# Edge phase of a graph layer: the second and third gather of a quad wait for products of the quad behind the replaced one

## The chip, the cores and the metric

The kernel runs on one core of a Trainium2 chip. The metric is device microseconds of that core, smaller is better. The core's engines appear in the profile as PE (TensorE's matmuls), PEld (its weight loads), DVE (VectorE), ACT (ScalarE), POOL (GpSimd) and SP (SyncE, which here only issues DMAs).

## The reference

A graph attention layer and a mixture of experts, each on layer-normed rows and added to its input. There are 3125 nodes with 256 features, 50000 edges sorted by their target `dst`, 4 heads of 64, 64 relations, 16 experts.

```python
enh = node_features + 0.1 * query_emb[None, :]
Q, K, V = (enh @ Wq + bq), (enh @ Wk + bk), (enh @ Wv + bv)        # each reshaped to (N, H, D)
mod_k  = K[src] + 0.2 * rel_w[edge_relations][:, None, :]
scores = einsum('ehd,ehd->eh', Q[dst], mod_k) / D ** 0.5
ex     = exp(scores - segment_max(scores, dst)[dst])
w      = ex / segment_sum(ex, dst)[dst]
agg    = segment_sum(w[:, :, None] * V[src], dst)
out    = where(deg > 0, agg, V).reshape(N, H * D) @ Wo + bo        # + row, layer norm, gamma, beta
```

The second layer routes each row to its best two of 16 experts (`silu(x w1) * (x w2)`, then `w3`) and adds the weighted results. The change lies in the first layer, in the work on the edges.

## The kernel before

The kernel has three parts, in order: the projections of all 25 node tiles (128 rows each), whose K and V rows are stored together, V first, in a table in HBM (`kv_table`, 2 KB a row); the edge phase; and then the output projection, the routing and the experts.

The edge phase handles the edges in 440 steps of 128 edges. Two steps are a pair (220 pairs), four steps a quad (110 quads, index g), two quads an octet (55). Eight quads make a chunk, in which the softmax is set right across segment borders.

**The ring.** POOL fetches the V and K rows of a quad with four indirect DMAs (`gather(g)`, L626 to L631), one for each step u, 128 rows of 2 KB each. They land in `ring`, which has 19 places used in turn and one unit more. `place(g)` is 5 g mod 19; V of quad g takes unit `place(g)`, K the next one. As 4 x 5 = 20 is 1 mod 19, V of quad g falls on the K rows of quad g - 4, and its K on the V rows of quad g - 15. So `gather(g)` waits for `a_red` of quad g - 4 (VectorE has reduced its scores, K is done with) and for `b_wv` of quad g - 15 (ScalarE has weighed its V rows). After these two waits all four DMAs are issued one behind the other. POOL does nothing else in the phase, in the order of g.

**VectorE's order** is written out by hand (L985 to L1024). For octet o, with quads 2o and 2o + 1:

- `add_relation(2o)` (L873) adds the relation to the gathered K; it waits for the quad's four gathers (`got`); then the one-hot of the relations (L863)
- `multiply(4o)` (L879), the product of K and Q of the first pair of quad 2o, counted by `a_prod`; `take_sums` (L891)
- `add_relation(2o + 1)`, `multiply(4o + 1)`, `take_sums`; once in a chunk the running maxima (L900 to L915)
- `reduce(2o)` (L885), counted by `a_red`; `multiply(4o + 2)`, `take_sums`, `multiply(4o + 3)`, the one-hot of the nodes (L858), `reduce(2o + 1)`, `take_sums`

`multiply(p)` waits for TensorE's query rows of pair p (`a_q`); `take_sums` waits for TensorE's sums of a pair 26 pairs behind (`b_mm`).

**TensorE**, per pair: query rows by one-hot (`queries`, L1730, three pairs ahead of the products), sums of weighted V rows by one-hot (`sums`, L1770); per octet the relations (L1739) and the turning of one-hots (L1745). **ScalarE** copies turned one-hots (`take_hot`, L1494) and weighs V rows (`weigh_lane`, L1500). **SP** loads rows of node and relation indices for each octet (L1285, L1289).

`Count.wait(eng, n)` (L117) issues nothing if n is negative, and else one wait for the semaphore to reach n + 1.

Of the kernel before, what the change touches and what calls it, by code (L numbers as in the profile page):

```python
# [49 lines left out]
DEPTH = 4  # L50
# [94 lines left out]
def build(nc, A, out):  # L145
    ctx = ExitStack()
    with ctx:
# [6 lines left out]
        def sem(name):  # L154
            return ctx.enter_context(nc.semaphore(name))
# [16 lines left out]
        def place(g):  # L172
            return g * STRIDE % PLACES
# [147 lines left out]
        def eb(name, shape, dt=F32):  # L321
# [145 lines left out]
        a_hot, a_typ, a_q, a_rel, a_add, a_prod, a_red = (  # L467
            Count(sem(n)) for n in ("a_hot", "a_typ", "a_q", "a_rel", "a_add", "a_prod", "a_red"))
# [107 lines left out]
        def _(pool):  # L576
# [49 lines left out]
            def gather(g):  # L626
                a_red.wait(pool, g - DEPTH)
                b_wv.wait(pool, 2 * (g + DEPTH - PLACES) + 1)
                for u in range(4):
                    pool.indirect_dma_start(ring[:, u, place(g) * D:(place(g) + 2) * D], None, kv_table,  # L630
                                            bass.IndirectOffsetOnAxis(ap=src_idx[:, 4 * g + u:4 * g + u + 1], axis=0)).then_inc(got[g % 4], 16)  # L631

            for g in range(DEPTH - 1):
                gather(g)
            pool.wait_ge(s_pe, 4)
            gather(DEPTH - 1)
            for g in range(DEPTH, QUADS):
                gather(g)
# [1341 lines left out]
```

## Time and profile before

| | |
|---|---|
| time, median of 3 | 1401.45 us (1399.32 to 1406.04) |
| the profiled execution | 1405.1 us, span 1403.3 us |
| mean granted clock of TensorE | 0.863 |
| busy in the span | PE 1091 us, DVE 895, POOL 728, ACT 666 |
| costliest group of POOL | L630, the gathers: 440 x 0.96 us = 423 us busy, 379 us idle before them |
| bytes moved | 215.8 MB, of these 132.7 MB by POOL's queue |

The span is the time from the first to the last instruction of one profiled execution. "Busy" counts an instruction's own time, not its wait. The idle time ahead of an instruction is put down to what released it: a line of another engine, a DMA, "issue" where the engine waited for nothing that the profile shows, or "remote" (in the chain of waits: "another core or an unknown queue") where the releaser isn't known.

### The profile page before, as it was taken

Reading aid. Unit: us, or ns where it says so; the run is one execution under the profiler, and the core shown is the slowest. Engines: PE = TensorE matmul, PEld = TensorE weight load, DVE = VectorE, ACT = ScalarE, POOL = GpSimd, SP = SyncE. Lnnn points to the kernel's source line nnn. Section 1 sums busy time; section 2 is a strip of 40 time slices with the busy share of each in tenths; the row PEclk is TensorE's granted clock in tenths of the full one; section 3 lists DMA queues with packets and bytes.
Section 4 is the critical chain, followed back from the end, with each engine's and each line's share of the span. In section 5 each row is a group of like instructions: output and inputs, shape, how many; then the busy total and the mean of one; then the engine's idle time right before and its main releaser. Section 6 shows DMA issues by size and latency. Waiting matters only on the chain.

```text
span 1403.3 us, 23897 instructions
## 1 busy us (share of the span) xinstructions
PE 1091.3 (78%) x7032; PEld 856.5 (61%) x7033; DVE 894.6 (64%) x1856; ACT 665.9 (47%) x2365; POOL 728.0 (52%) x714
## 2 busy tenths in 40 slices
PE   8977655776657766676766767799689999999996
PEld 3444334554545544454445545566479999989996
DVE  4666756777667765766767768889954444343442
ACT  5522346666566665666656657756621111111110
POOL 5454555544555545554465545466245555454663
PEclk9987788878787787778887878999589999999999
DMA  6265566655656556555665656701745444655332
GB/s 209 93 192 182 172 196 193 188 167 167 212 175 199 161 163 212 166 171 158 188 204 180 182 164 194 241 1 65 244 117 138 88 95 91 183 137 125 55 50 30
DMA packets 112993, 215.77 MB, mean 154 GB/s; under 512 B 19403, under 2 KB 57211, under 8 KB 112891
## 3 DMA queue, kind: packets, MB, share of 16 engines
q0 software_dynamic: 47488, 132.68, 34.1%
q1 hardware_dynamic: 59973, 80.16, 17.9%
q10 hardware_dynamic: 5430, 1.73, 0.6%
q8 instruction: 45, 0.74, 0.2%
q14 instruction: 57, 0.47, 0.1%
HBM read 191.96 MB, written 22.54 MB: 153 GB/s over the span
## 4 chain that ended last, share of the span: by engine, by line
PE 36%; ACT 16%; another core or an unknown queue 13%; DVE 11%; issue 11%; DMA 9%; DVEq 1%; SPq 0%; POOL 0%; POOLq 0%; ACTq 0%; PEldq 0%
ACT wv L1500 12%; DMA out<-room,slot_i 8%; PE qe_ps L1918 8%; PE qe_ps L1730 5%; PE bank L1927 5%; PE bank L1770 4%; PE bank L1918 3%; PE qe_ps L1770 2%; ACT hotf L1494 1%; DVE ring L879 1%; PE qe_ps L1835 1%; PE qe_ps L1648 1%; PE bank L1745 1%; PE bank L1648 1%
## 5 line engine op out<-in xcount | busy, mean ns | idle before, releaser
L630 POOL DMA_INDIRECT ring<-kv_table,src_idx x440 | 423.3, 962 | 379.2 <-DVE score L885 253.1
L1500 ACT ACTIVATE wv<-ring,wgt 128x64 f32<-128x64 f32 x1628 | 407.6, 339 | 75.0 <-remote 71.3
L1730 PE MATMUL qe_ps<-q,hot_t 128*128 x1320 | 229.7, 310 | 141.1 <-issue 102.1
L1730 PEld LDWEIGHTS qe_ps<-q,hot_t 128*128 128x128 bf16 x1320 | 131.4, 108 | 207.7 <-issue 180.1
L1770 PE MATMUL bank<-wv,hotf 128*128 128x260 f32 x588 | 195.5, 457 | 46.3 <-issue 40.1
L695 POOL DMA_INDIRECT out<-room,slot_i x64 | 126.4, 1974 | 155.2 <-DMA out<-room,slot_i 71.9
L1918 PEld LDWEIGHTS qe_ps<-xg_t,ring 128*128 128x128 f32 x1536 | 182.8, 193 | 11.3 <-issue 7.3
L1918 PE MATMUL qe_ps<-xg_t,ring 128*128 128x128 f32 x1536 | 183.8, 277 | 6.7 <-DVE ring L1231 6.0
L1619 ACT ACTIVATE act<-qe_ps 128x512 f32<-128x512 f32 x64 | 38.2, 597 | 302.4 <-PE qe_ps L1918 152.1
L879 DVE TENSOR_TENSOR ring<-ring,qe_ps 128x512 f32<-128x512 f32 x220 | 148.9, 678 | 41.9 <-remote 34.7
L1770 PEld LDWEIGHTS bank<-wv,hotf 128*128 128x128 f32 x588 | 125.1, 231 | 74.4 <-issue 47.5
L873 DVE TENSOR_TENSOR ring<-ring,bank 128x1024 f32<-128x1024 f32 x110 | 133.2, 1211 | 25.6 <-remote 17.2
L1494 ACT ACTIVATE hotf<-bank 128x512 f32<-128x512 bf16 x110 | 60.8, 593 | 178.1 <-remote 138.9
L885 DVE TENSOR_REDUCE score<-ring 128x16 f32<-128x1024 f32 x110 | 133.3, 1212 | 0.2
L1927 PE MATMUL bank<-ring 128*128 x512 | 121.0, 379 | 0.0
L891 DVE TENSOR_TENSOR acc<-acc,bank 128x260 f32 x147 | 61.3, 417 | 82.8 <-remote 79.8
L1770 PE MATMUL qe_ps<-wv,hotf 128*128 128x260 f32 x292 | 98.7, 462 | 11.7 <-issue 9.0
L1231 DVE COPY ring<-ring 128x2048 f32 x64 | 78.9, 1234 | 43.0 <-issue 37.8
L1927 PEld LDWEIGHTS bank<-ring 128*128 128x128 f32 x512 | 92.3, 190 | 10.1 <-issue 0.2
L689 POOL DMA_INDIRECT ring<-x_table,slot_i x64 | 72.8, 1137 | 34.1 <-issue 17.4
L1770 PEld LDWEIGHTS qe_ps<-wv,hotf 128*128 128x128 f32 x292 | 63.1, 235 | 26.0 <-issue 13.4
L1252 DVE TENSOR_TENSOR ring<-act,qe_ps 128x512 f32<-128x512 f32 x32 | 22.0, 687 | 73.5 <-ACT act L1619 68.5
(339 smaller groups left out, 1505.5 us busy)
## 6 DMA issues: line engine op xcount, KB each, us to landing
ring<-in_w SPq DMA_DIRECT2D x48, 512.0 KB, 6.4
t_row<-t_rows SPq DMA_DIRECT2D x55, 256.0 KB
d_row<-d_rows SPq DMA_DIRECT2D x55, 256.0 KB
ring<-kv_table,src_idx POOLq DMA_INDIRECT x440
kv_table<-ring SPq DMA_DIRECT2D x25, 256.0 KB, 2.0
out<-acc SPq DMA_DIRECT2D x26, 128.0 KB, 1.7
x_table<-ring SPq DMA_DIRECT2D x26, 128.0 KB, 1.8
ring<-in_x SPq DMA_DIRECT2D x12, 256.0 KB, 8.8
```

The source lines that it names most:

```text
L630: pool.indirect_dma_start(ring[:, u, place(g) * D:(place(g) + 2) * D], None, kv_table, bass.IndirectOffsetOnAxis(ap=src_idx[:, 4 * g + u:4 ...
L695: pool.indirect_dma_start(out, bass.IndirectOffsetOnAxis(ap=slot_i[:, b:b + 1], axis=0), y_st[:, b % YB, :], None, compute_op=ALU.add).the ...
L873: v.tensor_tensor(k, k, rel_ps[:, at:at + 4 * HD].rearrange("p (u d) -> p u d", u=4).unsqueeze(2).to_broadcast([P, 4, H, HD]), ALU.add).th ...
L879: v.tensor_tensor(k, k, q_ps[p % AHEAD].rearrange("p (u c) -> p u c", u=2), ALU.mult).then_inc(a_prod.sem, 1)
L885: v.tensor_reduce(s, by_head(k_rows(g)), AX.X, ALU.add).then_inc(a_red.sem, 1)
L1231: v.tensor_copy(w_block[:, b % 2, :], w[:, 0:2 * KC * HID]).then_inc(f_cw.sem, 1)
L1494: act.activation(hotf[:, g % HF_N, :, :], turn_ps.bitcast(BF16)[:, at:at + 4 * P].rearrange("p (u c) -> p u c", u=4), ACT.Copy).then_inc(b ...
L1500: ins = act.activation(wv[:, g % WV_N, u, h, 0:HD], v_rows(g)[:, u, h * HD:(h + 1) * HD], ACT.Copy, scale=w[:, col:col + 1])
L1730: ins = pe.matmul(q_ps[p % AHEAD][:, u * D:(u + 1) * D], hot_t[:, p // 4 % HB_N, hot_cols(p, u)], tile_of(q3, q_tiles[p % 4])[:, k * D:(k ...
L1770: ins = pe.matmul(task_bank(("sum", p))[:, 0:H * HB], hotf[:, g % HF_N, u, :], wv[:, g % WV_N, u, :, :].rearrange("p h d -> p (h d)"), sta ...
L1918: ins = pe.matmul(bank[1 + 2 * m + i][:, h * P:(h + 1) * P], w_block[:, i, at:at + P], xg_t[:, i, c * P:(c + 1) * P], start=(c == 0), stop ...
L1927: ins = pe.matmul(bank[6 + i][:, 0:D], hid_t[:, i, c * P:(c + 1) * P], w[:, at:at + D], start=(c == 0), stop=(c == HC - 1))
```

## The change

Inside the loop over the four gathers of a quad, POOL gets a wait ahead of the second gather (u = 1) and another ahead of the third (u = 2). For quad g the first is for product 2 (g - 4) + 2, the first product of quad g - 3; the second is for product 2 (g - 4) + 3, that quad's second product. The fourth gather stands behind the third in POOL's order and has no wait of its own. Quads 0 to 3 have no new wait. The waits of before stay.

```diff
                 a_red.wait(pool, g - DEPTH)
                 b_wv.wait(pool, 2 * (g + DEPTH - PLACES) + 1)
                 for u in range(4):
+                    if u in (1, 2):
+                        a_prod.wait(pool, 2 * (g - DEPTH) + 1 + u if g >= DEPTH else -1)
                     pool.indirect_dma_start(ring[:, u, place(g) * D:(place(g) + 2) * D], None, kv_table,
                                             bass.IndirectOffsetOnAxis(ap=src_idx[:, 4 * g + u:4 * g + u + 1], axis=0)).then_inc(got[g % 4], 16)
```

## Rows read from the trace of the kernel before

**Rows 1.** The page's head: the span of the profiled execution.

```profile
span 1403.3 us, 23897 instructions
```

**Rows 2.** Windows, the edge phase: length, busy us (instructions) by engine, clock, DMA share, GB/s.

```profile
92.00:895.00 803.00, 543.68 (x3498) 393.75 (x3498) 559.99 (x1025) 479.91 (x1887) 417.81 (x435) 0.80 0.59 182
```

**Rows 3.** Waits in 92 to 895 us: us in total, times, longest.

```profile
POOL ring L630 <- DVE score L885: 253.1, 52, 9.7
...
ACT hotf L1494 <- remote: 138.9, 24, 8.6
```

**Rows 4.** The chain of waits in order of time: start us, us, what.

```profile
89.70 4.04 another core or an unknown queue
...
805.73 4.97 another core or an unknown queue
```

**Rows 5.** Timeline of PE, 492 to 500 us: start, us, instruction [idle before, releaser].

```profile
494.19 0.38 PE L1770 MATMUL bank<-wv,hotf 128*128 128x260 f32 x1 [1.04 <-issue]
...
496.33 0.38 PE L1770 MATMUL bank<-wv,hotf 128*128 128x260 f32 x1 [1.03 <-issue]
...
499.92 0.37 PE L1730 MATMUL qe_ps<-q,hot_t 128*128 x1 [0.33 <-issue]
```

**Rows 6.** Windows outside and in slow spells of PE (PE, PEld, DVE, ACT, POOL).

```profile
479.40:492.80 13.40, 13.40 (x93) 10.97 (x93) 13.23 (x22) 11.47 (x47) 7.54 (x8) 0.79 0.50 158
492.80:499.90 7.10, 2.13 (x7) 0.84 (x6) 1.41 (x3) 1.60 (x7) 4.14 (x5) 0.92 0.86 271
499.90:511.20 11.30, 10.78 (x78) 8.43 (x78) 11.14 (x17) 8.95 (x36) 5.73 (x6) 0.75 0.41 119
511.20:515.40 4.20, 0.97 (x12) 0.32 (x7) 0.44 (x2) 0.00 (x0) 1.95 (x3) 1.00 0.96 316
...
738.30:747.20 8.90, 8.23 (x64) 6.62 (x64) 8.87 (x14) 8.72 (x36) 4.92 (x6) 0.84 0.47 136
...
680.10:690.50 10.40, 9.20 (x72) 7.17 (x72) 10.11 (x16) 8.94 (x36) 6.11 (x7) 0.86 0.51 136
```

**Rows 7.** Timeline of POOL: the gathers that begin or end a burst.

```profile
482.36 0.95 POOL L630 DMA_INDIRECT ring<-kv_table,src_idx  x1 [5.23 <-DVE score L885]
...
497.21 0.95 POOL L630 DMA_INDIRECT ring<-kv_table,src_idx  x1 [0.30 <-issue]
503.94 0.94 POOL L630 DMA_INDIRECT ring<-kv_table,src_idx  x1 [5.79 <-DVE score L885]
...
509.06 0.95 POOL L630 DMA_INDIRECT ring<-kv_table,src_idx  x1 [0.30 <-issue]
...
521.76 0.94 POOL L630 DMA_INDIRECT ring<-kv_table,src_idx  x1 [8.00 <-DVE score L885]
...
682.57 0.94 POOL L630 DMA_INDIRECT ring<-kv_table,src_idx  x1 [4.13 <-DVE score L885]
...
740.75 0.95 POOL L630 DMA_INDIRECT ring<-kv_table,src_idx  x1 [4.27 <-DVE score L885]
```

**Rows 8.** Windows: two slices of 2 us at the end of a burst.

```profile
498.00:500.00 2.00, 0.54 (x3) 0.26 (x3) 0.00 (x0) 0.00 (x0) 0.16 (x1) 0.69 1.06 400
502.00:504.00 2.00, 2.00 (x22) 1.48 (x21) 2.00 (x4) 2.00 (x10) 0.06 (x1) 0.50 0.00 0
```

**Rows 9.** Timeline of DVE, 490 to 511 us: reductions (L885), products (L879), an addition (L873).

```profile
490.44 1.21 DVE L885 TENSOR_REDUCE score<-ring 128x16 f32<-128x1024 f32 x1
...
495.64 0.69 DVE L879 TENSOR_TENSOR ring<-ring,qe_ps 128x512 f32<-128x512 f32 x1 [2.12 <-remote]
...
501.53 0.68 DVE L879 TENSOR_TENSOR ring<-ring,qe_ps 128x512 f32<-128x512 f32 x1
...
502.46 1.21 DVE L885 TENSOR_REDUCE score<-ring 128x16 f32<-128x1024 f32 x1
...
509.50 1.21 DVE L873 TENSOR_TENSOR ring<-ring,bank 128x1024 f32<-128x1024 f32 x1
```

**Rows 10.** Line 873 by itself: what its engine waited for (us, times).

```profile
  DMA ring<-kv_table,src_idx: 8.4, 2
```

## The prediction

> **What bounds the kernel now.** I read the windows first. The edge phase, from 92 to 895 us, is 803 of the 1403.3 us of the span, and the change touches nothing outside it [rows 1, 2]. No engine is busy for more than 70% of it (VectorE 560 us, TensorE 544, ScalarE 480, POOL 418), so some wait that recurs is the bound. The waits view says where: POOL stands 253.1 us, in 52 breaks, until VectorE has reduced the scores of a quad; ScalarE's copy of turned one-hots stands 138.9 us for a releaser that the trace doesn't name [rows 3]. The chain of waits has the same nameless entry, in 31 pieces of 2 us and more, together 180 us; the first and the last are shown [rows 4].
>
> The timeline of TensorE shows what hides behind that name. From 492.8 us on it issues a matmul or a weight load only every 0.7 us (or twice that, where a load lies between), though none of them waits for a semaphore ("issue") [rows 5]. In the window 492.8 to 499.9 that makes 7 + 6 = 13 instructions, against 93 + 93 = 186 in the 13.4 us before it; VectorE is busy 1.4 of these 7.1 us, and so POOL gets no further quads free [rows 6]. I call this a collapse. POOL's timeline sets it in its place: POOL issues twelve gathers from 482.36 to 497.21, one each 1.25 us, then stands 5.79 us, starts again at 503.94, and after eight gathers stands 8.00 us [rows 7]. TensorE is back to its pace at 499.92 [rows 5], 2.7 us after the start of the last gather, when the gathers' bytes have nearly all arrived: the two slices from 498 and from 502 us move 400 and 0 GB/s [rows 8]. The next collapse, 511.2 to 515.4 [rows 6], repeats it: it starts late in the burst of eight and ends soon after its last gather. So the phase swings: a burst of gathers, a collapse in the last part of the burst, a break, the next burst. What ends last in each swing is the end of the burst, and then VectorE's way to the reduction that frees the next quad.
>
> **The change, part by part.** Nothing is removed. 106 quads (5th to 110th) get two waits each on POOL, ahead of their second and third gather, for the first and the second product of the quad behind the replaced one. Queued behind them on POOL are the rest of the quad and all later gathers; VectorE's addition of the relations, later ScalarE's weighing, wait for those.
>
> The wait instructions: in the burst from 503.94 the fifth gather, at 509.06, stands behind two waits of today that are met already, and the gap before it is the same 0.30 us as inside a quad [rows 7]. So a met wait costs 0. If that cover went, 212 waits of some hundredths would come out of POOL's 253 us of standing [rows 3], a few us at most.
>
> What is held: the last quad of the burst shown was freed by the reduction that ends at 491.65 (490.44 + 1.21), and its gathers started 1.25 us apart, the last at 497.21. The two products that the new waits want end at 496.33 and 502.21 [rows 9]. So the second gather starts at 496.3 and not at 494.7, the third at 502.2 and not at 496.0, the fourth at 503.5. Setting all gathers beside all products of the trace in this way, the third gather is held in 47 of 106 quads, mostly the last quad of a burst; inside a burst POOL is behind VectorE and the waits are met.
>
> What that gives: up to two gathers, 2.5 us of traffic, no longer fall into a collapse. But they are only moved to the front of the next burst, so what counts is when that starts. It starts when the second product ends, 502.21, and not when the reduction behind it ends, 503.67: 1.46 us earlier [rows 9]. So a break of 5.5 us gets about 1.5 us shorter, with as many gathers per burst, if TensorE gets as far as before.
>
> What it takes back: TensorE gets less far after a short break. Breaks of 5.23 and 5.79 us [rows 7] lie in stretches with 186 and 156 loads and matmuls between two collapses, mean 171 at 5.51 us; breaks of 4.13 and 4.27 us in stretches with 72 + 72 = 144 and 64 + 64 = 128, mean 136 at 4.20 [rows 6, 7]. That is 27 instructions less for 1 us less of break. A break of 4.0 us then leaves 171 - 40 = 131.
>
> The sum: a gather takes (3498 + 3498) / 435 = 16.1 loads and matmuls [rows 2], and the two collapses shown still issue 13 and 19, mean 16 [rows 6]. A swing before has (171 + 16) / 16.1 = 11.6 gathers and takes 1.25 us for each, plus the break less the usual 0.30: 1.25 + 5.2 / 11.6 = 1.70 us per gather. After: (131 + 16) / 16.1 = 9.1 gathers, 1.25 + 3.7 / 9.1 = 1.66 us. The difference, 0.04 us, holds for the two swings in three whose break isn't the long one (8.00 us, in which the chunk's scores pass from engine to engine [rows 7]): 440 x 2/3 = 293 gathers, 12 us. The price of a shorter break is the unknown; its ends are: no loss at all, 1.25 + 3.7 / 11.6 = 1.57, which gives 293 x 0.13 = 38 us (57 if the long breaks shrink too); and the steepest pair of rows, 186 at 5.23 against 128 at 4.27, 60 instructions per us, so 171 - 90 = 81, 6.0 gathers and 1.87 us: 293 x 0.17 = 50 us lost. I take the slope of the means, since the short breaks in the rows are of the size that is expected.
>
> TensorE's clock: after the collapse it is granted 0.50 (the 1.2 GHz level) in the slice from 502 us, and VectorE is busy for all of that slice [rows 8], so a cold TensorE costs nothing there. I count 0 for it.
>
> **The rivals.**
> *Slower: more collapses.* If the steep pair is right, the shorter break starts TensorE's next stretch with so little that the swings get short, and each pays its 2.7 us of tail anew. It decides from 35 instructions per us on (then 118 are left, 8.3 gathers, and both swings take 1.70 us per gather), not far above my 27. For it: the two pairs of rows scatter widely. Against: the pair 156 at 5.79 and 144 at 4.13 gives only 7. Time: 1401 + 50 = 1451 at the steep end, some 1425 half way.
> A late gather pulls the same way: in the example the fourth starts at 503.5, and traffic was over within 4.8 us of the last issue (497.21 to 502) [rows 7, 8], so it lands by 508.3, 1.2 us ahead of the addition at 509.50 [rows 9] that needs it. VectorE waited for gathers 8.4 us in all, twice [rows 10]. I count 0; 1 us in each of the 33 odd quads among the 47 would be 33 us.
>
> *Same: the collapse has nothing to do with the gathers' bytes.* The 0.7 us don't change between 494 and 499 us [rows 5], whatever the traffic does. If the collapse came from TensorE's own stream, holding two gathers would neither shorten nor delay it: 1401 us. Against it: the two collapses have a DMA share of 0.86 and 0.96, the quick stretches 0.41 to 0.51 [rows 6].
> The Trainium skill's page "SBUF — State Buffer", section "Who interferes with whom", states that "DMA never contends with a compute engine" and that TensorE never waits for another user of SBUF. By that rule gathers can't hold TensorE and the time stays at 1401; the windows named in the sentence before it speak for some other meeting place than SBUF, which no row here shows.
>
> *Faster by more: nothing is taken back.* A short break does as well as a long one: 1401 - 38 = 1363, down to 1344. For it: the pair with slope 7.
>
> **How the numbers follow.** The profiled execution took 1405.1 us (span 1403.3), 3.7 us above the median of 1401.45; the sum is a difference and is taken from the median: 1401.45 - 12 = 1389. Chances: the forecast with a small gain (1365 to 1394) 0.38; the larger gain 0.14; same, by the rival or because gain and loss meet (1394 to 1408) 0.22; slower by more collapses or late gathers 0.26. A measurement of this kernel can tell about 0.5%, 7 us, from no change. So faster 0.52, same 0.22, slower 0.26. The range runs from 1348, inside the larger gain, to 1425, half way up the steep end; about 0.15 is left out.
>
> **What would show it.** In the profile after: the second or third gather of a burst's last quad waits for the product line and not for the reduction; POOL's breaks of 5 to 6 us shrink to about 4; bursts shorter than twelve; the stretches between collapses hold some 130 instructions; the nameless pieces get shorter, about 5 us in place of 6. It is wrong if the breaks keep their length, if the stretches keep 170 instructions (larger gain) or fall below 118 (slower), or if VectorE's additions wait for gathers.

## The result, and the profile after

The changed kernel takes 1348.58 us (median of ten runs, 1340.94 to 1355.06) against 1401.14 us (1396.66 to 1412.58) for the kernel before on the same chip: ratio 0.9618, 95% interval 0.959 to 0.9646. It is faster, by 52.6 us, where the prediction said 12. The ratios leave out three slow executions: two of the kernel before on the second chip of the experiments (3343 and 5103 us) and the profiled one of `e5_fixed_pause` (1340.86 us), from which only the lengths of POOL's gaps are used.

Lines behind the change are two higher than before: the gathers are L632, the addition L875, the products L881, the reduction L887, the sums L893. The page's head, and the chain that ended last by engine (its nameless part, 9%, was 13% before):

```profile
span 1348.0 us, 23897 instructions
...
PE 49%; DVE 20%; issue 15%; another core or an unknown queue 9%; ACT 4%; DVEq 2%; DMA 1%; POOL 0%; POOLq 0%; ACTq 0%; SPq 0%; PEldq 0%
```

The edge phase as one window (length, then busy us and instructions of PE, PEld, DVE, ACT, POOL, clock, DMA share, GB/s):

```profile
92.00:843.00 751.00, 533.07 (x3482) 391.88 (x3482) 551.24 (x1015) 476.58 (x1869) 413.14 (x433) 0.80 0.64 192
```

Against [rows 2] the phase went from 803 to 751 us. These 52 us are nearly all of the 55.3 us by which the profiled span is shorter. VectorE's work in the phase hardly changes, but its idle time falls from 803 - 560 = 243 to 751 - 551 = 200 us. The clock is 0.80 in both.

The waits in 92 to 845 us (us in total, times, longest):

```profile
POOL ring L632 <- DVE ring L881: 178.6, 104, 5.6
...
ACT hotf L1496 <- remote: 93.3, 24, 6.4
DVE ring L875 <- remote: 92.1, 23, 8.5
...
DVE acc L893 <- remote: 62.6, 13, 7.5
POOL ring L632 <- DVE score L887: 53.9, 17, 5.4
```

POOL stood 253.1 us in 52 breaks [rows 3]; now it stands 178.6 + 53.9 = 232.5 us in 121. So there is nearly as much standing, but in pieces of 1.9 us in place of 4.9, and most of it ends with a product, as the change wants. In POOL's whole timeline, gaps of 2 us and more between two gathers are 53, of 3.3 us in the mean, with 8.0 gathers from one to the next; before they were 42, of 5.7 us, with 10.0 gathers. Those of 5 us and more went from 30 to 3.

The nameless pieces of the chain of waits (start us, us, what; two of them):

```profile
151.35 5.88 another core or an unknown queue
...
743.64 6.35 another core or an unknown queue
```

Of 2 us and more there are 24 in the phase, together 113 us, where the chain of [rows 4] had 31 with 180 us. The first of the 24 is long, 16.09 us from 89.27 on; without the first piece of either kernel they take 4.2 us each in place of 5.9.

POOL's timeline over some bursts (start us, us, instruction, idle time before it and its releaser):

```profile
477.26 0.94 POOL L632 DMA_INDIRECT ring<-kv_table,src_idx  x1 [4.13 <-DVE ring L881]
...
490.44 0.94 POOL L632 DMA_INDIRECT ring<-kv_table,src_idx  x1 [2.67 <-DVE ring L881]
...
509.09 0.95 POOL L632 DMA_INDIRECT ring<-kv_table,src_idx  x1 [0.30 <-issue]
513.45 0.95 POOL L632 DMA_INDIRECT ring<-kv_table,src_idx  x1 [3.42 <-DVE ring L881]
514.70 0.95 POOL L632 DMA_INDIRECT ring<-kv_table,src_idx  x1 [0.30 <-issue]
515.96 0.95 POOL L632 DMA_INDIRECT ring<-kv_table,src_idx  x1 [0.30 <-issue]
517.50 0.95 POOL L632 DMA_INDIRECT ring<-kv_table,src_idx  x1 [0.60 <-DVE ring L881]
519.57 0.94 POOL L632 DMA_INDIRECT ring<-kv_table,src_idx  x1 [1.12 <-DVE ring L881]
...
527.07 0.94 POOL L632 DMA_INDIRECT ring<-kv_table,src_idx  x1 [0.30 <-issue]
530.75 0.94 POOL L632 DMA_INDIRECT ring<-kv_table,src_idx  x1 [2.73 <-DVE ring L881]
```

Breaks of 5.23, 5.79 and 8.00 us [rows 7] are now 4.13, 2.67, 3.42 and 2.73 us, and behind them come small gaps of 0.60 and 1.12 us. Gaps of 0.65 us and more are 95 in the whole timeline, 53 before: besides the longer ones counted above, 42 of under 2 us with 49 us in all, where there were 11 with 14 us.

And the stretches of TensorE with the collapses between them (columns as above):

```profile
474.70:484.37 9.67, 9.50 (x61) 7.11 (x62) 9.13 (x14) 8.95 (x36) 4.76 (x6) 0.72 0.58 176
484.37:490.21 5.84, 1.87 (x7) 0.68 (x6) 2.34 (x4) 0.44 (x1) 2.79 (x3) 0.71 0.71 217
490.21:509.21 19.00, 14.51 (x101) 11.06 (x101) 16.63 (x37) 14.37 (x59) 11.74 (x13) 0.82 0.64 191
509.21:511.96 2.75, 0.44 (x2) 0.47 (x2) 0.00 (x0) 0.00 (x0) 0.82 (x1) 0.78 0.77 249
511.96:524.57 12.61, 12.60 (x87) 10.14 (x86) 12.37 (x21) 10.68 (x43) 7.57 (x9) 0.78 0.62 180
524.57:529.62 5.05, 1.41 (x8) 0.53 (x6) 1.50 (x3) 2.39 (x11) 2.83 (x3) 0.82 0.75 214
```

The three stretches hold 123, 202 and 173 loads and matmuls; [rows 6] had 186, 156, 128 and 144. The collapses are still there, but shorter. Counted over the phase in PE's timeline (a collapse is at least three loads or matmuls in a row with 0.7 or 1.4 us between starts) there are 31 with 138 us, where before there were 40 with 221 us. Their number depends on where one is cut: with all steps from 0.55 to 1.7 us counted, a load and a matmul within 0.05 us taken as one, pieces under 1.9 us left out and neighbours less than 1.5 us apart joined, there are 36 with 157 us, and before 38 with 235 us. Both counts say some 80 us less; that there are fewer collapses only the first says.

By the second count, a stretch between two collapses holds 162 loads and matmuls in the mean, where before it held 169. Of its 35 stretches 11 have more than one break of 2 us or longer, before 4 of 37: after the change, POOL often breaks without a collapse.

### The profile page after: what moved, and what is told of

Its sections match the earlier page's. It is cut to its first block, busy times and chain, and to the rows that moved or that the text cites. A ratio compares the mean times of both kernels' runs of the same rounds, so it can differ in the third digit from the quotient of the medians.

```text
span 1348.0 us, 23897 instructions
## 1 busy us (share of the span) xinstructions
PE 1083.7 (80%) x7032; PEld 855.8 (63%) x7033; DVE 893.4 (66%) x1856; ACT 666.9 (49%) x2365; POOL 718.4 (53%) x714
## 4 chain that ended last, share of the span: by engine, by line
PE 49%; DVE 20%; issue 15%; another core or an unknown queue 9%; ACT 4%; DVEq 2%; DMA 1%; POOL 0%; POOLq 0%; ACTq 0%; SPq 0%; PEldq 0%
PE qe_ps L1920 13%; PE bank L1929 8%; PE qe_ps L1732 6%; DVE ring L881 5%; PE bank L1772 5%; PE bank L1920 4%; DVE acc L893 2%; PE qe_ps L1772 2%; DVE score L887 2%; ACT wv L1502 2%; DVE ring L875 2%; PE qe_ps L1650 2%; PE qe_ps L1837 1%; PE bank L1747 1%
## 5 line engine op out<-in xcount | busy, mean ns | idle before, releaser
L632 POOL DMA_INDIRECT ring<-kv_table,src_idx x440 | 420.5, 956 | 338.0 <-DVE ring L881 178.6
L1732 PE MATMUL qe_ps<-q,hot_t 128*128 x1320 | 239.3, 319 | 137.7 <-issue 87.3
L1732 PEld LDWEIGHTS qe_ps<-q,hot_t 128*128 128x128 bf16 x1320 | 135.3, 111 | 210.3 <-issue 179.7
L1772 PE MATMUL bank<-wv,hotf 128*128 128x260 f32 x588 | 187.9, 451 | 19.0 <-issue 12.7
L875 DVE TENSOR_TENSOR ring<-ring,bank 128x1024 f32<-128x1024 f32 x110 | 133.5, 1213 | 98.2 <-remote 92.1
L697 POOL DMA_INDIRECT out<-room,slot_i x64 | 116.2, 1815 | 153.7 <-DMA out<-room,slot_i 102.6
L881 DVE TENSOR_TENSOR ring<-ring,qe_ps 128x512 f32<-128x512 f32 x220 | 148.9, 678 | 10.1 <-PE qe_ps L1732 6.3
L887 DVE TENSOR_REDUCE score<-ring 128x16 f32<-128x1024 f32 x110 | 133.3, 1212 | 0.2
L1772 PE MATMUL qe_ps<-wv,hotf 128*128 128x260 f32 x292 | 95.9, 457 | 7.3 <-issue 5.1
L893 DVE TENSOR_TENSOR acc<-acc,bank 128x260 f32 x147 | 61.4, 417 | 43.1 <-remote 34.4
```

The lines of the kernel that those rows point to most:

```text
L697: pool.indirect_dma_start(out, bass.IndirectOffsetOnAxis(ap=slot_i[:, b:b + 1], axis=0), y_st[:, b % YB, :], None, compute_op=ALU.add).the ...
L875: v.tensor_tensor(k, k, rel_ps[:, at:at + 4 * HD].rearrange("p (u d) -> p u d", u=4).unsqueeze(2).to_broadcast([P, 4, H, HD]), ALU.add).th ...
L881: v.tensor_tensor(k, k, q_ps[p % AHEAD].rearrange("p (u c) -> p u c", u=2), ALU.mult).then_inc(a_prod.sem, 1)
L887: v.tensor_reduce(s, by_head(k_rows(g)), AX.X, ALU.add).then_inc(a_red.sem, 1)
L893: v.tensor_tensor(a, a, task_bank(("sum", pair))[:, 0:H * HB], ALU.add).then_inc(b_acc.sem, 1)
L1732: ins = pe.matmul(q_ps[p % AHEAD][:, u * D:(u + 1) * D], hot_t[:, p // 4 % HB_N, hot_cols(p, u)], tile_of(q3, q_tiles[p % 4])[:, k * D:(k ...
```

## The experiments

The kernel before took 1368 to 1395 us on the chips of the experiments, not 1401; each ratio is against it on the same chip. Experiments without a ratio are single executions. All diffs are against the kernel before; a gather's line is `pool.indirect_dma_start(ring[:, u, ...`, in the loop over u in `gather(g)`. "Collapses: 35, 187 us" means their count and total in the phase, counted as above. For the kernel before on the second chip they are just these. Cut the second way, a count moves by up to 5 and a total by up to some 50 us, so only large differences between them say anything.

### Which wait, and how much of it

**One wait alone.** `e1_first_product`:

```diff
+                    if u in (1,):
+                        a_prod.wait(pool, 2 * (g - DEPTH) + 1 + u if g >= DEPTH else -1)
```

> Only the new wait ahead of the second gather stays. Theory A (the gain is the traffic that no longer falls into a collapse; a shorter break costs nothing): this wait holds little, as in even quads the first product comes right behind the reduction; a quarter of the 52 us at most, 1385 to 1398. Theory B (the gain comes from the small pauses inside the bursts, in which TensorE recovers): both waits make pauses, so about half, 1370 to 1380.

`e2_second_product` has the same with `u in (2,)`:

> Only the new wait ahead of the third gather stays. Theory A: it alone keeps the last two gathers of a burst out of the collapse, so most of the gain, 1345 to 1362. Theory B: about half of the gain, 1370 to 1380.

Measured: the first wait alone 1375.47 us, ratio 1.003 (0.9996 to 1.0064), collapses 37, 188 us. The second alone 1347.30 us, ratio 0.9843 (0.9781 to 0.9904), collapses 30, 139 us. So the second wait works by itself and the first doesn't.

**A third wait.** `e3_also_reduction` has both waits of the change, and one ahead of the fourth gather:

```diff
+                    if u == 3 and g >= DEPTH:
+                        a_red.wait(pool, g - DEPTH + 1)
```

> Both new waits, and the fourth gather waits in addition for the reduction of the quad behind the replaced one. Theory A: one more gather leaves the collapse, 1325 to 1345, as long as VectorE's additions don't wait for gathers. Theory C (a late gather is what limits further pacing): in odd quads the fourth gather now starts some 6 us ahead of its addition, and waits for gathers show at the additions: 1350 to 1380.

Measured: 1342.58 us, ratio 0.9802 (0.9741 to 0.9863), collapses 34, 154 us. Holding the fourth gather longer doesn't bring a second gain.

**Both kernels on another chip.** `c1_after` is the changed kernel as it is, `c0_before` the kernel before:

> The changed kernel as it is, beside the parts of it on one chip. If the wait ahead of the second gather is worth nothing beside the other one, it comes out within 0.5% of the kernel with the second product's wait alone (1347 us there), and 1.5 to 2% below the kernel before on the same chip; if the two waits add up, lower by a few us more.

> The kernel before as it is, for its profile on this chip. It took 1370 us on the chip of the last runs and 1401 us on the first. Theory: the difference lies in the edge phase, with fewer or shorter collapses (some 185 us in all in place of some 220), and nothing outside the phase differs by more than 5 us.

Measured: 1329.04 us for the changed kernel, ratio 0.9696 (0.965 to 0.9741), collapses 33, 144 us; 1370.49 us in one execution of the kernel before, collapses 35, 187 us. That the kernel before takes some 31 us less here than the 1401 us of the result goes with its collapses, some 30 us less of them. The gain repeats, somewhat smaller. The intervals of 0.9843 (second wait alone, first chip of the experiments) and 0.9696 (both waits, second chip) don't meet, but they come from two chips, so how the gain divides between the two waits stays open.

### Is it the bytes, the rows, or the gathers at all?

**Half the bytes.** `e4_half_bytes`, in which the gathers fetch 1 KB rows in place of 2 KB from the fifth quad on (so the fetched values are not those that the layer needs):

```diff
-                    pool.indirect_dma_start(ring[:, u, place(g) * D:(place(g) + 2) * D], None, kv_table,
+                    pool.indirect_dma_start(ring[:, u, place(g) * D:(place(g) + 2) * D] if g < DEPTH else k_rows(g)[:, u, :], None,
+                                            kv_table if g < DEPTH else kv_table.rearrange("r (a c) -> (r a) c", a=2),
```

> The kernel before, no new wait; from the fifth quad on each gather fetches 1 KB rows in place of 2 KB rows (as many descriptors, half the bytes, only one of K and V, so the attention is computed on wrong rows). Traffic theory (collapses come from the gathers' bytes): collapses become rare or vanish and the phase comes near POOL's 10 us per octet, 560 to 640 us of phase, 1160 to 1240 in all. Own-stream theory (TensorE slows for a reason of its own stream): some 40 collapses as before, 1380 to 1405.

Measured: 1370.11 us, the kernel before 1370.19; collapses 31, 184 us. The phase and one of its collapses as windows:

```profile
92.00:870.00 778.00, 536.81 (x3499) 390.89 (x3499) 556.72 (x1025) 480.18 (x1888) 418.66 (x433) 0.81 0.39 116
...
517.70:524.10 6.40, 1.54 (x6) 0.58 (x4) 0.00 (x0) 0.00 (x0) 3.52 (x4) 0.73 0.35 102
```

The collapse runs at a DMA share of 0.35, and ends 2.9 us after the start of the burst's last gather (521.18), much as it did with twice the bytes (2.7 us). The number of bytes isn't the cause.

**Half the rows.** `e6_half_rows`, where from the 20th quad on a gather fetches the rows of 64 partitions alone, and the upper half of the work is done on old rows:

```diff
+                    n = P if g < PLACES else P // 2
+                    pool.indirect_dma_start(ring[0:n, u, place(g) * D:(place(g) + 2) * D], None, kv_table,
+                                            bass.IndirectOffsetOnAxis(ap=src_idx[0:n, 4 * g + u:4 * g + u + 1], axis=0)).then_inc(got[g % 4], 16)
```

> The kernel before, where from the 20th quad on each gather fetches only the rows of partitions 0 to 63 (as many DMAs, half the rows and bytes; the upper half of the attention is computed on old rows). Halving the bytes alone changed nothing. If the number of rows (descriptors) that POOL writes causes the collapses, they become rare and the time falls below 1260; if it is the number of gather instructions, or TensorE's own stream, some 30 to 40 collapses stay and the time is within 2% of the kernel before.

Measured: 1401.29 us beside 1368.12 for the kernel before, collapses 33, 195 us. Fewer rows don't help either. With half the rows the gathers start 1.21 us apart in the median and not 1.25; whether that makes this kernel slower wasn't followed up.

**No gathers.** `e9_no_gathers` leaves out every gather after the 20th quad; VectorE then goes by ScalarE's weighing of an earlier quad and computes on what lies in the ring:

```diff
-            for g in range(DEPTH, QUADS):
+            for g in range(DEPTH, PLACES + 1):
...
-                v.wait_ge(got[g % 4], 64 * (g // 4 + 1))
+                if g <= PLACES:
+                    v.wait_ge(got[g % 4], 64 * (g // 4 + 1))
+                else:
+                    b_wv.wait(v, 2 * (g + DEPTH - PLACES) + 1)
```

> The kernel before, where the gathers end after the 20th quad; all later quads are computed on what lies in the ring (the attention is on wrong rows), with VectorE waiting for ScalarE where the gather did. If POOL's gathers cause the collapses, there are none after some 180 us and the phase runs at VectorE's pace of about 10 us per octet, 1140 to 1200 in all. If TensorE collapses of itself, some 30 collapses stay and the time is above 1340.

Measured: 1189.15 us, the kernel before 1373.38. The window behind the gathers (the last three still run in its first 3 us):

```profile
212.00:680.00 468.00, 375.43 (x2967) 289.87 (x2966) 459.21 (x866) 418.76 (x1702) 2.29 (x3) 0.95 0.18 56
```

VectorE is busy for 459 of 468 us, and TensorE's clock is granted 0.95. Of the five collapses, 22 us, the last ends by 217 us. So the gathers do hold TensorE, and by the two runs with half of the bytes it isn't by how much they move.

### What a fixed pause does

All of these put small fills of POOL (`pool.memset` of an unused part of a tile, chained, 0.15 to 0.2 us each) ahead of gathers, from the fifth quad on, and change nothing else. They keep the old order of work and no product is waited for.

**Four fills ahead of the third gather.** `e5_fixed_pause`:

```diff
+                    if u == 2 and g >= DEPTH:
+                        for _ in range(4):
+                            c(pool.memset(iota_row[:, 64:128], 0.0))
```

> The kernel before with four small chained memsets on POOL ahead of the third gather of each quad: a pause of some 1 to 1.5 us that isn't tied to VectorE. Theory B (pauses inside a burst are what helps): collapses fall by a third or more, 2% or more below the kernel before. Theory A (what helps is that gathers are held while TensorE is down): the pause falls into collapses as well and only makes bursts longer, equal to the kernel before or up to 3% slower.

Measured: 1309.00 us, ratio 0.9538 (0.9482 to 0.9595). A pause of 0.76 us in each quad, which knows nothing of VectorE, does more than the change on the same chip (1329.04 us).

**The change and the four fills together.** `e8_waits_and_pause`:

> The changed kernel plus the fixed pause of four memsets. Theory B (the new waits work only through the pauses that they make): nothing to add, the time of the fixed pause alone, 1300 to 1318. Theory A (holding gathers while TensorE is down is a gain of its own): the two add up, 1275 to 1295.

Measured: 1316.42 us, ratio 0.962 (0.9563 to 0.9676), collapses 17, 70 us. The waits add nothing to the pause.

**Other sizes and places.** `e7_short_pause` has two fills in place of four, `e10_pause_odd` four in odd quads alone (`and g % 2`):

> As the kernel with the fixed pause (1309 us against 1368 before), with two memsets in place of four: about 0.4 us of pause per quad in place of 0.8. If any gap in POOL's issue lets TensorE recover, the gain stays at 3% or more; if a gap must be as long as the 0.8 us, the gain falls below 1.5% and collapses are back at 150 us or more.

> The kernel before with the fixed pause of four memsets in odd quads only, one pause per eight gathers. Collapses begin after 6 to 10 gathers issued back to back, so theory B gives something between, 1325 to 1345, with 80 to 140 us of collapses; if it is only the slower mean pace of POOL that counts, half of the gain, about 1340.

`e12_long_odd_pause` has eight fills in odd quads, `e13_longer_pause` seven in every quad:

> The kernel before with eight memsets (1.6 us) ahead of the third gather of odd quads only: the same mean pace as the good kernel, gaps half as many and twice as long. Pace theory: 4 to 5% below the kernel before. Run-length theory (after 6 to 10 gathers without a gap TensorE is down, whatever came before): little gain, -1 to +2%, some 150 us of collapses or more.

> The kernel before with seven memsets (1.4 us) ahead of the third gather of each quad: POOL then needs some 2 x 6.4 = 12.8 us per octet, 704 us for the phase if nothing else limits it. If longer gaps remove the collapses that the 0.8 us left (61 us), it comes out near 1290 to 1310, bound by POOL; if collapses stay, above 1320.

`e11_spread_pause` has one fill ahead of every gather, `e14_even_pause` two:

```diff
+                    if g >= DEPTH:
+                        for _ in range(2):
+                            c(pool.memset(iota_row[:, 64:128], 0.0))
```

> The kernel before with one memset ahead of every gather: the same 0.8 us of pause per quad as the good kernel, as 0.2 us per gather. Pace theory (what counts is the mean rate of gathers): 4 to 5% below the kernel before and some 60 us of collapses. Gap theory (a single gap must be long enough for TensorE to recover): no gain, or slower by 1 to 2% as with 0.4 us.

> The kernel before with two small fills ahead of every gather of the quads from the 5th on, so that gathers never start closer than about 1.6 us to each other, with no longer gap anywhere. In mean this is the pace of the run with seven fills ahead of the third gather of each quad (three gathers 1.25 us apart and a gap of 2.63: mean 1.60 us), in which the collapses went from some 35 to one. PACE THEORY: what counts is how many gathers are issued in a stretch of time: then collapses all but vanish here too (under 20 us in all), POOL's own 1.6 us per gather sets the phase, and the time is 1310 to 1350 us. GAP THEORY: TensorE is released only by a gap of some length between two starts (2.0 us in the run with four fills ahead of the third gather): then 100 us of collapses or more stay, and with the slower issue on top the time is 1370 us or more.

The spacing in the table is the mean distance of gathers' starts in a burst that waits for nothing, from the timelines: 1.25 us between gathers without a fill, and the median distance across the fills.

| run | mean spacing, us | time, us | ratio (interval) | collapses, us |
|---|---|---|---|---|
| kernel before | 1.25 | 1368 to 1395 | 1 | 35, 187 |
| `e7_short_pause` | (3 x 1.25 + 1.60) / 4 = 1.34 | 1389.48 | 1.0122 (1.0073 to 1.0171) | 24, 158 |
| `e10_pause_odd` | (7 x 1.25 + 2.01) / 8 = 1.35 | 1394.82 | 1.0175 (1.0123 to 1.0227) | 35, 186 |
| `e11_spread_pause` | 1.39 | 1391.46 | 1.0118 (1.0011 to 1.0224) | 28, 155 |
| `e5_fixed_pause` | (3 x 1.25 + 2.01) / 4 = 1.44 | 1309.00 | 0.9538 (0.9482 to 0.9595) | not counted |
| `e12_long_odd_pause` | (7 x 1.25 + 2.85) / 8 = 1.45 | 1313.64 | 0.9569 (0.9487 to 0.965) | 25, 103 |
| `e13_longer_pause` | (3 x 1.25 + 2.63) / 4 = 1.60 | 1317.41 | 0.9601 (0.9525 to 0.9678) | 1, 4 |
| `e14_even_pause` | 1.60 | 1324.26 | 0.9504 (0.9469 to 0.9539) | 1, 6 |

Sorted by spacing the runs fall into place, whether the pause lies in one gap for eight gathers, one for four, or ahead of each. Up to 1.39 us there is no gain (1 to 2% are lost, though two of the three runs show less of collapses by either count; the rule may miss part of their slow spells), at 1.44 the time is 4 to 5% less, at 1.60 the collapses are gone. POOL's timeline shows the even spacings, first one fill (`e11_spread_pause`), with a slow spell of TensorE in the same stretch as a window. In it loads and matmuls come in small groups, 0.7 or 1.4 us apart, and so there are more of them (34) than in the collapses above:

```profile
522.41 0.95 POOL L633 DMA_INDIRECT ring<-kv_table,src_idx  x1 [0.27 <-issue]
523.80 0.95 POOL L633 DMA_INDIRECT ring<-kv_table,src_idx  x1 [0.27 <-POOL iota_row L632]
525.20 0.95 POOL L633 DMA_INDIRECT ring<-kv_table,src_idx  x1 [0.27 <-POOL iota_row L632]
```

```profile
522.80:531.20 8.40, 3.31 (x17) 1.91 (x17) 1.12 (x3) 1.23 (x6) 6.77 (x13) 0.66 0.70 190
```

then two fills (`e14_even_pause`), with the whole phase as a window:

```profile
508.38 0.95 POOL L633 DMA_INDIRECT ring<-kv_table,src_idx  x1 [0.27 <-POOL iota_row L632]
509.33 0.37 POOL L632 MEMSET iota_row<- 128x64 f32 x2
509.98 0.95 POOL L633 DMA_INDIRECT ring<-kv_table,src_idx  x1 [0.27 <-ACT wv L1513]
510.93 0.38 POOL L632 MEMSET iota_row<- 128x64 f32 x2
511.58 0.95 POOL L633 DMA_INDIRECT ring<-kv_table,src_idx  x1 [0.27 <-POOL iota_row L632]
```

```profile
92.00:805.00 713.00, 494.78 (x3480) 373.54 (x3481) 550.85 (x1013) 473.31 (x1868) 558.31 (x1281) 0.85 0.67 201
```

With a gather every 1.60 us the phase moves 201 GB/s, more than the 182 of [rows 2], and hardly a gap as long as a break is left (one of over 3.5 us from start to start). So it is the pace that decides, not the length of a gap. The new bound is plain: 440 gathers by 1.60 us are 704 of the 713 us, and the addition waits for them (line 876 by itself):

```profile
  DMA ring<-kv_table,src_idx: 159.5, 45
```

**A version that beats both kernels** is thus one without the waits: a slower issue by POOL. `e5_fixed_pause`, `e12_long_odd_pause`, `e13_longer_pause` and `e14_even_pause` have ratios from 0.9504 to 0.9601, measured on different chips, so no order among them is claimed; the change beside `e5_fixed_pause` on one chip is 1329.04 against 1309.00 us.

## Why the prediction was right and wrong

**Where the bound lies: right.** Nearly the whole gain is in the edge phase, by way of the collapses and POOL's standing. That TensorE's collapse comes late in a burst of gathers and ends soon after its last holds in the stretches of the profiles that were read for it.

**A met wait costs nothing: right.** The profile after has gathers behind a met wait on a product with the same 0.30 us gap as any other:

```profile
505.34 0.95 POOL L632 DMA_INDIRECT ring<-kv_table,src_idx  x1 [0.30 <-DVE ring L881]
```

**What is held: too little.** The prediction set the gathers of the trace of before beside its products, found the third gather held in 47 quads, and let the waits be met inside a burst. After, POOL stands for a product 104 times, also inside bursts (the 0.60 and 1.12 us at 517.50 and 519.57). The gaps of 0.65 to 2 us, 49 us in all where there were 14, are a cost that the prediction left out. The breaks it had at 4.0 us; those of 2 us and more have a mean of 3.3. It also kept every third break long; of 5 us and more there are 3 in place of 30.

**What it takes back: far too much, and this is the step that failed.** The prediction read from four stretches of [rows 6, 7] that TensorE gets 27 loads and matmuls less far for each 1 us that a break is shorter, so a swing after would hold 131 + 16 = 147. That price made 12 us of a gain of 38. The whole trace of before doesn't show it. Its 33 stretches with one break of 2 us or longer hold 126 loads and matmuls in the mean where the break is under 4.6 us (5 stretches), 182 from 4.6 to 5.6 us (11), 146 from 5.6 to 6.5 us (6) and 159 above that (11); a line through all of them rises by 3 per us. The two pairs were four points of this scatter. The profile after agrees with the small size: breaks of 3.3 us in place of 5.7, and stretches of 162 in place of 169, which is 3 per us again. Bursts did get shorter, 8.0 gathers for 10.0, about as far as forecast (9.1 for 11.6), but for another reason: 53 breaks stand beside 36 collapses, so many a burst now ends without one.

With 3 in place of 27 the prediction's own sum would be: (166 + 16) / 16.1 = 11.3 gathers, 1.25 + 3.7 / 11.3 = 1.58 us per gather, 293 x 0.12 = 35 us, and 440 x 0.12 = 53 us with the long breaks shrinking too, as they did. That this estimate comes so near to the measured 52.6 is in part luck, since the breaks came out shorter than its 4.0 us and the gaps under 2 us went against them. The rival "nothing is taken back", 1363 down to 1344 us, is the one that came, at 1348.6; it was given 0.14.

The fixed pauses show that a break's length isn't what TensorE's recovery goes by. The two kernels with 1.60 us spacing and hardly a break have one collapse each, and `e10_pause_odd`, with extra gaps of 2.01 us and 39 breaks of 2 us and more, 5.4 us in the mean, keeps its 35. What a long break holds beyond that is time lost.

**Why the collapses come: half wrong.** The prediction put them down to the gathers' bytes, by the DMA shares of [rows 6]. With half the bytes the time is 1370.11 against 1370.19 us and the collapses stay. What the runs tie them to is the pace at which POOL issues gathers, one each 1.25 us. The rival "same" fell with the result: TensorE does depend on the gathers. By the rule of the Trainium skill's page "SBUF — State Buffer", section "Who interferes with whom", DMA and compute engines don't meet in SBUF. For the bytes the run with half of them agrees with it; that the collapses end without gathers (1189.15 us) speaks for something other than SBUF that goes with the pace of the issue.

**Late gathers and more collapses: rightly counted at 0.** VectorE's addition waited for gathers 6.1 us, twice, as in [rows 10] (8.4 us, twice):

```profile
  remote: 92.1, 23
  DMA ring<-kv_table,src_idx: 6.1, 2
```

The 92.1 us of nameless waits in the first row were 17.2 us (3 times) before. They are no late gathers, since the last gather of each of these 23 quads had started at least 12 us ahead of the addition. The nameless waits ahead of the sums went the other way, from 119.8 us (25 times) to 62.6 us: VectorE now more often stands at the addition when a collapse comes.

**How the waits come to shorter collapses.** They slow the pace, as the fixed pauses do. Take for each gather from 110 us on the mean of the six spacings behind it, and ask whether TensorE is in a collapse 0.6 us after its start (by the second count of collapses above). In the kernel before it is for 113 of 142 gathers where the mean is under 1.4 us, and for 7 of 244 where it is 1.6 us or more; in the changed kernel for 79 of 107 and for 8 of 276. So the same pace goes with collapses in both, and the change leaves fewer gathers at it. The long stretch from 490.21 to 509.21 us is an example: its 13 gathers start at 490.44 to 509.09, one each 18.65 / 12 = 1.55 us with the gaps in between. This is a reading of two traces; that pace is the cause rests on the fixed pauses.

**What stays open.** What in the chip ties TensorE's issue to POOL's issue of gathers wasn't found: not the number of bytes or of rows, and what is left wasn't tried apart. That TensorE waits for its own code to be loaded doesn't fit: of the 69 packets of 8 and 16 KB that the queues named "instruction" move in the phase of before, 16 start inside a collapse, 23%, where the collapses are 29% of the phase. Why spacings of 1.34 to 1.39 us cost 1 to 2% isn't known either.

## What to carry to other kernels

Where one engine's long break seems to let another recover, test whether the break or the rush ahead of it is what counts: a delay of fixed length in the rushing queue does it in three lines. A price that hangs on a slope through two pairs of rows is the weakest term of a sum: read it over all the stretches of the trace first (here 33, and 3 per us came out in place of 27). Where its two ends differ in sign, an end without it deserves a large chance. And a resource that is busy during a stall (here the DMA engines) isn't its cause until the stall has been seen to change with it.

## What was not expected of the hardware

TensorE falls to one load or matmul per 0.7 us while POOL issues indirect gathers one each 1.25 us, with no wait in the profile, and with a DMA share of 0.35 as well as 0.86. At 1.39 us it still comes only in small groups (34 loads and matmuls in 8.4 us). At one gather per 1.60 us it keeps going, though more GB/s are moved over the phase (201 against 182). Slowing POOL's queue by 0.19 us per gather took 4.6% from the kernel's time, while 0.14 us per gather took nothing.
